# Constants waited for once, the first bias product at the front, and zero matmuls behind it and ahead of five attention stages

**Profile.** How to read it: one execution, slowest core, us unless ns; L and a number is a source line. 1 busy time by engine, 2 the same in 40 slices (tenths; PEclk the granted TensorE clock), 3 DMA queues, 4 the chain that set the end, 5 groups by cost and what they waited for, 6 DMA issues and landing times.

```text
span 95.3 us, 2004 instructions; the slowest of 8 cores (90.3 to 95.3 us)
## 1 busy us (share of the span) xinstructions
PE 83.5 (88%) x608; PEld 69.4 (73%) x608; DVE 70.3 (74%) x274; ACT 63.7 (67%) x204; POOL 11.9 (12%) x21
## 2 busy tenths in 40 slices
PE   5923997999999899999999999998599994999960
PEld 1303795899899799999999998776268873866720
DVE  1049659258799994856987979775968999999980
ACT  1504260158698959887867777473996899999910
POOL 3005799200000000000020000220020000000000
PEclk9997599999999999999999999999966999999999
DMA  2698996000000000000000000000000000002022
GB/s 20 227 254 159 292 415 256 6 0 0 10 0 0 3 0 0 0 7 0 0 0 0 0 0 7 3 0 0 3 0 0 0 7 0 0 0 65 0 86 80
DMA packets 2602, 4.53 MB, mean 48 GB/s; under 512 B 416, under 2 KB 1568, under 8 KB 2592
## 3 DMA queue, kind: packets, MB, share of 16 engines
q1 hardware_dynamic: 2160, 3.88, 13.7%
q10 hardware_dynamic: 432, 0.52, 1.9%
HBM read 3.88 MB, written 0.52 MB: 46 GB/s over the span
## 4 chain that ended last, share of the span: by engine, by line
PE 55%; ACT 18%; DVE 13%; DMA 5%; issue 4%; POOL 1%; DVEq 0%; ACTq 0%
PE gate_ps L496 11%; ACT probs L677 8%; PE gate_ps L531 8%; PE gate_ps L493 6%; DMA xn<-x_nat 5%; ACT gate L648 4%; PE work_ps L444 4%; PE work_ps L463 4%; PE gate_ps L583 3%; PE work_ps L603 2%; PE work_ps L551 2%; PE gate_ps L510 2%; PE gate_ps L571 2%; PE work_ps L571 2%; ACT tanh_c L655 2%
## 5 line engine op out<-in xcount | busy, mean ns | idle before, releaser
L648 ACT ACTIVATE gate<-gate_ps,gate_bias 128x128 f32<-128x128 f32 (+2 forms) x78 | 26.4, 413 | 7.1 <-PE gate_ps L531 4.8
L496 PE MATMUL gate_ps<-h_t,wih 128*128 128x128 f32 (+1 forms) x104 | 17.0, 296 | 0.1
L677 ACT ACTIVATE probs<-probs,neg_max 128x256 f32<-128x256 f32 x32 | 15.9, 511 | 0.6 <-DVE neg_max L849 0.6
L496 PEld LDWEIGHTS gate_ps<-h_t,wih 128*128 128x128 f32 x104 | 14.7, 189 | 0.7 <-issue 0.4
L531 PE MATMUL gate_ps<-h_step,whh 128*128 128x128 f32 (+1 forms) x80 | 12.8, 294 | 0.0
L531 PEld LDWEIGHTS gate_ps<-h_step,whh 128*128 128x128 f32 x80 | 10.8, 190 | 0.8 <-issue 0.3
L655 ACT ACTIVATE tanh_c<-cell 128x256 f32<-128x256 f32 (+2 forms) x22 | 7.8, 360 | 3.1 <-DVE cell L781 2.1
L404 POOL TENSOR_TENSOR rstd<-veps,minus_half 128x2 f32<-128x2 f32 x4 | 2.8, 690 | 51.4 <-DVE veps L704 51.4
L444 PE MATMUL work_ps<-adjt,h_nat 128*128 128x256 f32 x12 | 4.1, 475 | 3.3 <-ACT h_nat L627 3.3
L677 ACT ACTIVATION_READ_ACCUMULATOR probs<-probs,neg_max 128x1 f32 x32 | 6.5, 203 | 0.0
L849 DVE CUSTOM_DVE_ANT_0 probs<-work_ps,mask 128x256 f32<-128x256 f32 x16 | 6.0, 420 | 0.0
(11 more groups left out here) (140 smaller groups left out, 194.0 us busy)
## 6 DMA issues: line engine op xcount, KB each, us to landing
wih<-wih_t SPq DMA_DIRECT2D x2, 512.0 KB, 9.5
whh<-whh_t SPq DMA_DIRECT2D x1, 512.0 KB, 10.5
xt<-x_t SPq DMA_DIRECT2D x1, 512.0 KB, 10.8
out<-y_t SPq DMA_DIRECT2D x4, 128.0 KB, 1.8
adjt<-adj_t ACTq DMA_DIRECT2D x1, 256.0 KB, 5.5
xn<-x_nat SPq DMA_DIRECT2D x2, 128.0 KB, 5.5
xn<-x_nat ACTq DMA_DIRECT2D x2, 128.0 KB, 6.3
gcn<-gcn_w SPq DMA_DIRECT2D x1, 256.0 KB, 6.5
```

The costliest lines, as they stand in the source:

```text
L496: last = mm(gate_ps[s][:, part, at:at + n], wih[:, p - 1, g, :], window(s, i), start=first, stop=FIRST[i], skip_group_check=True)
L648: nc.scalar.activation(gate[:, s, i % 2, g, 0:n], gate_ps[s][:, part, at:at + n], ACT.Tanh, bias=gate_bias[:, p - 1, g:g + 1], scale=(1.0 ...
L677: last = nc.scalar.activation(probs[:, s, stage[2], qt, :], probs[:, s, stage[2], qt, :], ACT.Exp, scale=-1.0, bias=neg_max[:, s, b, qt, h ...
```

**Starting point.**

| what | value |
|---|---|
| median of 3 runs, slowest core | 96.96 us (96.95 to 97.36) |
| profiled execution, span of its slowest core (core 7) | 95.3 us |
| span and mean granted TensorE clock, core 0 | 94.5 us, 1.000 |
| span and mean granted TensorE clock, core 1 | 90.3 us, 1.000 |
| cores 2, 3, 4, 5, 6 | 94.5, 93.0, 93.9, 93.6, 93.9 us; clock 0.964 to 0.982 |
| core 7, mean granted clock | 0.964 |
| core 7, busy PE, DVE, ACT | 83.5, 70.3, 63.7 us |
| core 7, DMA of the first xn on the chain | 5.23 us |

**Task.**

```python
h = relu(layernorm(x))
# graph block 0: two graph convolutions, then an LSTM over windows of p = 1..4 nodes
h = relu(adj @ (h @ Wg0 + bg0))
h = relu(adj @ (h @ Wg1 + bg1))
for p in 1, 2, 3, 4:
    last = lstm_last(Wih[p-1], Whh[p-1], bih[p-1] + bhh[p-1], windows_of_p_nodes(h))
    h[:, last node of each window] = last
x = x + h
# graph block 1: masked attention, 4 heads of 32
q, k, v = split(relu(layernorm(x)) @ W)
out = softmax(q @ k.T / sqrt(32) + mask(adj)) @ v
x = x + out
```

**Change tried.** The stage B0 moves to the front of TensorE's order and multiplies a tile of ones with `adj` in place of the repeated bias; VectorE then scales the row sums with the bias column (B0c leaves ScalarE). Three matmuls of zeros (`zr`) follow B0. Up to four zero matmuls stand ahead of five attention stages, between the claim of the stage's bank and the wait for its input. Waits on data that is loaded or made once are kept only at the first stage that needs them, and MX loses its memset of `wait_carrier`. A zr takes its place in the rotation of the banks.

```diff
 ORDER = { "tensor": [
-        ("G1", 0, 0), ("B0", 0), ("G2", 0, 0), ("G1", 0, 1), ("C1", 0), ...
+        ("B0", 0), ("zr", 0, 3), ("G1", 0, 0), ("G2", 0, 0), ("G1", 0, 1), ("C1", 0), ...
 "scalar": [
-        ("LC", 0, 0), ("LC", 0, 1), ("Z", 0, 0), ("B0c", 0), ("LC", 1, 1), ("LC", 1, 0), ...
+        ("LC", 0, 0), ("LC", 0, 1), ("Z", 0, 0), ("LC", 1, 1), ("LC", 1, 0), ...
 "vector": [
-        ..., ("LB", 0, 1), ("LA", 1, 1), ("LA", 1, 0), ("LB", 1, 1),
+        ..., ("LB", 0, 1), ("LA", 1, 1), ("B0c", 0), ("LA", 1, 0), ("LB", 1, 1),
...
+ZEROS = {
+    ("Q", 1, 0): 4, ("PT", 0, 6): 2, ("T1", 1, 1): 1, ("T2", 1, 1): 1, ("S", 1, 1): 4,
+}
+def leads(engine, stage, belongs):
+    return stage == next(x for x in ORDER[engine] if belongs(x))
...
+            def zeros(use, dst):
+                for _ in range(ZEROS.get(use, 0)):
+                    mm(dst, warm[:, 0:P], warm[:], start=True, stop=True)
...
-            pe.wait_ge(ident_ready, 1)
             for stage in ORDER["tensor"]:
+                if name == "zr":
+                    dst = claim(stage)
+                    for _ in range(stage[2]):
+                        mm(dst, warm[:, 0:P], warm[:], start=True, stop=True)
                 elif name == "B0":
                     pe.wait_ge(adj_t_in, 16)
-                    pe.wait_ge(gcn_w_in, 16)
+                    pe.wait_ge(ones_ready, 1)
-                        last = mm(dst, bg0_rep, adjt[:, st, :], ...)
+                        last = mm(dst, ones[:], adjt[:, st, :], ...)
...
                 elif name in ("Q", "K"):
-                    pe.wait_ge(qkv_w_in, 16)
+                    dst = claim(stage)
+                    zeros(stage, dst)
                     pe.wait_ge(*was_read(("T2", s, part)))
+                    if leads("tensor", stage, lambda x: x[0] in ("Q", "K", "V")):
+                        pe.wait_ge(qkv_w_in, 16)
...
                 elif name == "S":
+                    zeros(stage, claim(uses_of(stage)[0]))
...
                 elif name == "PT":
+                    dst = claim(stage)
+                    zeros(stage, dst)
                     pe.wait_ge(probs_ready[s], ordinal("scalar", ("EX", s, stage[2])))
-                    dst = claim(stage)
...
-                if name == "B0c":                                 # scalar
-                    nc.scalar.activation(minus_bias0[:], bank_of(use)[:, 0:T], ACT.Copy, scale=-1.0)
+                elif name == "B0c":                               # vector
+                    dve.wait_ge(*was_filled(use))
+                    dve.wait_ge(gcn_w_in, 16)
+                    ts(minus_bias0[:], bank_of(use)[:, 0:T], bg0_col, -1.0, ALU.mult, ALU.mult).then_inc(*release(use))
...
                 elif name == "MX":
-                    dve.wait_ge(mask_ready, 1)
                     dve.wait_ge(*was_filled(use))
-                    nc.vector.memset(wait_carrier[:, n:n + 1], 0.0)
+                    if leads("vector", stage, lambda x: x[0] == "MX"):
+                        dve.wait_ge(mask_ready, 1)
```

More of the change, by code:

```diff
@@ L195, in bank_uses @@
         if stage[0] == "x" and stage[2] == 0 and stage[1] not in before_gates:
-            before_gates[stage[1]] = [use for bank, use in free if bank in gates and use is not None]
+            before_gates[stage[1]] = [use for bank, use in free if bank in gates and use is not None and use[0] != "zr"]
             free = [x for x in free if x[0] not in gates]
@@ L199, in bank_uses @@
             bank, last = free.pop(0)
-            count[bank] = count.get(bank, 0) + 1
+            count[bank] = count.get(bank, 0) + (use[0] != "zr")
             table[use] = (bank, count[bank], last)
@@ L224, in graph_block @@
         warm, table_warm = sb("warm", [P, BANK], BF16), sb("table_warm", [P, 1])
-        minus_half = sb("minus_half", [P, TILES])
+        minus_half, ones = sb("minus_half", [P, TILES]), sb("ones", [P, P])
         xn = sb("xn", [P, STREAMS, TILES, D])
@@ L228, in graph_block @@
         adjt = sb("adjt", [P, HALF_T, T])
-        gcn = sb("gcn", [P, 4, D])
-        wg0, bg0_rep, wg1, bg1_rep = (gcn[:, n, :] for n in range(4))
+        gcn = sb("gcn", [P, 3 * D + 1])
+        wg0, wg1, bg1_rep, bg0_col = gcn[:, 0:D], gcn[:, D:2 * D], gcn[:, 2 * D:3 * D], gcn[:, 3 * D:3 * D + 1]
         wih, whh = sb("wih", [P, MAX_SKIP, 4, P]), sb("whh", [P, MAX_SKIP - 1, 4, P])
@@ L268, in graph_block @@
         neg_max, prob_sum, sum_rec = (sb(n, [P, STREAMS, SB, HALF_T, HEADS]) for n in ("neg_max", "prob_sum", "sum_rec"))
-        wait_carrier = sb("wait_carrier", [P, STREAMS * UNITS])
         probs_t = sb("probs_t", [P, STREAMS, SB, HEADS, HALF_T * T])
@@ L279, in graph_block @@
             sem(n) for n in ("adj_q_in", "wih_in", "wih_rest_in", "whh_in", "whh_rest_in", "lstm_b_in", "qkv_w_in"))
-        warm_ready, zeroed, ident_ready = (sem(n) for n in ("warm_ready", "zeroed", "ident_ready"))
+        warm_ready, ones_ready, zeroed, ident_ready = (sem(n) for n in ("warm_ready", "ones_ready", "zeroed", "ident_ready"))
         bias_step, gate_bias_ready, mask_ready = sem("bias_step"), sem("gate_bias_ready"), sem("mask_ready")
@@ L317, in was_read @@
             bank, n, _ = USES[use]
-            return read[bank], sum(1 for other, (b, m, _) in USES.items() if b == bank and m <= n and other[0] != "G4")
+            return read[bank], sum(1 for other, (b, m, _) in USES.items() if b == bank and m <= n and other[0] not in ("G4", "zr"))
         def window(s, i, columns=h_t):
@@ L412, in claim @@
                 last = USES[use][2]
-                if last is not None:
+                if last is not None and last[0] != "zr":
                     pe.wait_ge(*was_read(last))
                 return bank_of(use)
+            def zeros(use, dst):
+                for _ in range(ZEROS.get(use, 0)):
+                    mm(dst, warm[:, 0:P], warm[:], start=True, stop=True)
             pe.wait_ge(warm_ready, 1)
@@ L419, in _ @@
                 mm(gate_ps[1][:, 1, :], warm[:, 0:P], warm[:], start=True, stop=True)
-            pe.wait_ge(ident_ready, 1)
             for stage in ORDER["tensor"]:
                 name, s = stage[:2]
-                if name == "B0":
+                if name == "zr":
+                    dst = claim(stage)
+                    for _ in range(stage[2]):
+                        mm(dst, warm[:, 0:P], warm[:], start=True, stop=True)
+                elif name == "B0":
                     pe.wait_ge(adj_t_in, 16)
-                    pe.wait_ge(gcn_w_in, 16)
+                    pe.wait_ge(ones_ready, 1)
                     dst = claim(stage)[:, 0:T]
                     for st in range(HALF_T):
-                        last = mm(dst, bg0_rep, adjt[:, st, :], start=st == 0, stop=st == HALF_T - 1)
+                        last = mm(dst, ones[:], adjt[:, st, :], start=st == 0, stop=st == HALF_T - 1)
                     last.then_inc(*fill(stage))
@@ L439, in _ @@
                     b = stage[2]
-                    pe.wait_ge(adj_t_in, 16)
                     pe.wait_ge(h0_ready[s], ordinal("scalar", ("LC", s, b)))
@@ L447, in _ @@
                     b = stage[2]
-                    pe.wait_ge(gcn_w_in, 16)
                     pe.wait_ge(*was_read(("G1", s, b)))
+                    if leads("tensor", stage, lambda x: x[0] == "G2"):
+                        pe.wait_ge(gcn_w_in, 16)
                     mm(claim(stage)[:, 0:T], wg0, z_t[:, s, batch_columns(b)], start=True, stop=True).then_inc(*fill(stage))
@@ L474, in _ @@
                             pe.wait_ge(*was_read(use))
-                    if p == 1:
+                    leads_step = leads("tensor", stage, lambda x: x[:3] == ("x", s, i))
+                    if p == 1 and leads_step:
                         pe.wait_ge(h2_hi_ready[s], ordinal("scalar", ("H2", s, k)))
-                    elif p == 2:
+                    elif p == 2 and leads_step:
                         pe.wait_ge(h_ready[s], k + 1)
-                    elif k == 0:
-                        pe.wait_ge(wih_rest_in, 16)
+                    elif p > SPLIT_P and k == 0 and leads_step:
                         pe.wait_ge(h_ready[s], i)
+                        if leads("tensor", stage, lambda x: x[0] == "x" and STEPS[x[2]][0] > SPLIT_P):
+                            pe.wait_ge(wih_rest_in, 16)
                     if p <= SPLIT_P:
-                        pe.wait_ge(w_step, split_no(p - 1))
+                        if leads("tensor", stage, lambda x: x[0] == "x" and STEPS[x[2]][0] == p):
+                            pe.wait_ge(w_step, split_no(p - 1))
                         weights = [(w_hi, 0), (w_lo, 0)]
                         if not FIRST[i]:
-                            pe.wait_ge(lower_ready[s], ordinal("vector", ("hl", s, k)))
+                            if leads_step:
+                                pe.wait_ge(lower_ready[s], ordinal("vector", ("hl", s, k)))
                             weights += [(w_hi, 1)]
@@ L503, in _ @@
```

(61 more changed lines are left out.)

**Predicted.** The prediction took the head to be bound by TensorE at its lower rate and the attention by ScalarE. Sum: 96.96 - 1.2 (head) - 0.8 (attention zeros) - 0.2 (memsets, waits) = 94.8 us, range 93.6 to 96.0.

**Outcome.** The kernel now needs 1.4% less time.

| | kernel before | changed kernel |
|---|---|---|
| median, us | 96.95 (96.78 to 97.36, 4 runs) | 95.91 (95.48 to 96.19, 4 runs) |
| ratio to before | | 0.9859, 95% interval 0.9815 to 0.9904 |
| span of the slowest core in the profiled run | 95.3 us | 94.2 us |
| cores whose clock row fell below 0.9 between 6 and 14 us | 2, 3, 5, 7 | none |
| cores whose clock row fell below 0.9 between 66 and 74 us | 2, 4, 6, 7 | none |

The ratio is worth 1.4 us (0.0141 x 96.95). In the later sessions some executions, of the kernel before above all, were disturbed on one die; the ratios leave them out, the medians do not, so the ratios are what is compared between kernels.

What follows compares the result with a forecast made beforehand.

Steps and rivals of the forecast that it cites:

- the one that the prediction put first: Head, TensorE path at its lower rate: moving B0 before h0 is ready gains 1.2 us of a 2.35 us ceiling.
- The clock holds in the head once B0 stands in front: Head, TensorE: B0 with three zero matmuls leaves it idle about 1 us instead of over 3, so the clock should hold.
- The head gains 1.2 us: Head, up to G4: 1.2 us counted of a 2.35 us ceiling, because VectorE takes over B0c and keeps the bias work.
- a risk that the prediction named: Head, VectorE: GpSimd's splitting of the weights can hold up its bias work; no separate size given.
- What the head wins is kept, for TensorE is nearly full up to the end of the LSTM: From G4 to the end of the LSTM: TensorE is nearly full, so the head's gain, counted as 1.2 us, is kept.
- Waits and memsets bring 0.2 us: The 16 memsets dropped from MX and the waits dropped give perhaps 0.2 us.
- The attention's zeros bring 0.8 us on the maximum over the cores: Attention: preventing core 7's clock fall wins about 0.8 us; core 0 becomes slowest, so the maximum falls by 0.8 us.
- Zeros ahead of stages that wait anyway are free: Zero matmuls ahead of waiting stages cost nothing; where one overruns its wait it costs some tenths.
- Slower, if B0 and the zeros run at the low rate and push G1 back: Head: seven matmuls near 3 us delay G1, H1 starts no earlier, attention zeros delay scores: about 97.6 us; slower, chance 0.04.

**Why the prediction was right in its direction and too large.**

The prediction was 94.8 us, 2.2 us below the kernel before; the ratio of the runs is worth 1.4 us and the medians lie 1.0 us apart. **The main cause of the gain is not the one that the prediction put first.** The cuts of waits on constants and of the memset in MX, which it priced at 0.2 us, gave a ratio of 0.9907 (0.9859 to 0.9956) alone, 0.9 us of the 1.4, and in the traces they shortened the LSTM by 0.5 to 0.6 us and the attention by 0.36 us on cores that kept their clock. The new head alone, with B0 and three zero matmuls at the front, gave 0.9951 (0.9876 to 1.0026), about 0.5 us, which cannot be told from nothing. The intervals of the two overlap, so it is the traces that rank them: the cut waits shorten these stretches on every core, and of what the new head won about half was lost again in the LSTM. That the measured 95.91 us lies 0.1 us inside the upper end of the forecast's range (93.6 to 96.0) is luck: the cut waits brought 0.7 us more than their price, against 1.1 us of costs that the sum left out. With the waits at 0.2 us the time would have been near 96.6 us, an estimate from these numbers.

- *The clock holds in the head once B0 stands in front.* Right for most cores. The first G1 took 2.05 us on core 7 before and 1.03 us after; it took 2.04 or 2.05 us on five of eight cores before and 1.03 to 1.13 us on seven after, and no clock row fell in the head in the profiled run of the changed kernel. The Trainium skill, TensorE: Matmul & The Clock Gate, What's actually happening, says that the low rate is the default and that activity releases it; the traces of core 7 agree, and without the three zeros, B0 alone kept G1 at 1.03 to 1.13 us on all cores. The zeros of the head were not seen to add anything. It is no guarantee: on core 6, where B0 started only at 6.38 us, B0 took 2.08 us, the zeros 1.49 and G1 1.38, and with VectorE's bias work moved ahead of H1, which leaves B0 and the zeros where they are, the clock fell in the head on two cores.
- *The head gains 1.2 us.* Right in size from the landing of the inputs, but not in the time of the slowest core. From the third batch's statistics to G4 core 7 took 8.23 us before and 6.83 after, 1.40 us less. But these statistics began 0.74 us later (8.53 and 9.27 us), so G4 started 0.66 us earlier (16.76 to 16.10). H1, which had waited for TensorE, now waited for VectorE: on seven of eight cores it started 1.65 us after the start of the last batch's statistics, where it had taken up to 3.4 us. On core 7 the input of the third batch landed at 9.24 us on the chain, and B0c (0.48 us) stood between two statistics. Then VectorE ran into GpSimd, a risk that the prediction named. A gate_bias instruction of 0.17 us took 1.20 us while GpSimd ran w_lo, and the two ended within 0.03 us of each other. The five cores with such an instruction need about 1.0 us more from the last statistics to G4 than the two free ones; three cores of the kernel before had one too. With the bias work put ahead of H1 the longest gate_bias instruction of a core took 0.17 to 0.61 us. The Trainium skill, SBUF — State Buffer, Who interferes with whom, calls the port pair that the two engines share an exclusive lock, which a tensor_scalar can need in its two-port mode: "Whoever issues first gets the shared pair for the whole instruction". The trace agrees, as w_lo started at 12.98 us, gate_bias at 13.08, and they ended together.
- *What the head wins is kept, for TensorE is nearly full up to the end of the LSTM.* This step failed. The new zr takes a turn in the rotation of the banks, and shifts G1 of the last batch from a work bank to a gate bank. The first x must wait for the copy that empties this bank: 0.52 us of waiting and a slower start (0.71 us for four matmuls against 0.47). With the zeros put outside the rotation alone, the stretch from G4 to the last gate activation fell from 50.6 to 49.9 us on all cores. So 0.74 us went back, half of the 1.40 us and more than the 0.66 us by which G4 came earlier on the slowest core.
- *Waits and memsets bring 0.2 us.* This term was the worst sized: 0.9 us. A second wait ahead of a gate activation left 0.09 us between the end of its matmuls and its start, against 0.02 us with one, and there are many such hand-offs on a path through three engines. How much of the 0.9 us is of this kind was not counted.
- *The attention's zeros bring 0.8 us on the maximum over the cores.* Half right. The clock did not fall, and the stretch to the last exponential went from the 21.1 us of four cores to 20.2 us on all. But by then the cut waits had brought it to 19.85 us where the clock held, so the zeros save 1.2 us on a core that falls and cost 0.4 us on all. Without them the ratio was 0.9868 (0.9773 to 0.9964), like that of the whole change.
- *Zeros ahead of stages that wait anyway are free.* Wrong for Q. Its bank is claimed only when ScalarE has read the last gates, and that wait ended last: its input had been ready. All four zeros (1.04 us) lay on the path, and ScalarE idled 0.39 us.
- *Slower, if B0 and the zeros run at the low rate and push G1 back.* Its first half came true on core 7: B0 took 1.67 us for its four matmuls where it takes 1.03 at the full rate, and G1 started 0.9 us after its input was ready, against 0.14 us before. The second half did not: H1 waited for VectorE, and the delay was absorbed.

For a core with its clock held, the stretch from the start of G4 to VectorE's last operation can be summed: 75.4 us before, less 0.9 for waits and memsets, plus 0.7 for the shifted banks, plus 0.4 for Q's zeros, gives 75.6 us; the changed kernel has 75.7 us. For a core whose clock fell in the attention, the 76.3 us of before become 75.7. The gain of the slowest core is thus 0.7 us in the head and 0.6 us behind it, and the cut waits pay for most of the two new costs.

**What to carry to other kernels.**

Where three engines hand small pieces to each other, count the waits ahead of each instruction: here a second wait, on something long done, stood for 0.07 us of a hand-off (0.09 against 0.02). Filler work must not take part in a rotation of buffers, and it belongs where its stage waits for its input, not where it waits for its buffer: look at which of the two waits ended last. When one engine is made faster, look at what runs next to the engine that takes over the path, here a tiny VectorE instruction under a long GpSimd one.

**What the hardware showed that was not expected.**

- The granted clock in the rows does not always tell the rate. On core 0 of the kernel before, the rows from 6 to 14 us say 1.00, but the first G1 took 2.04 us for its four matmuls, where it takes 1.03 to 1.13 us on seven cores of the changed kernel. The ten matmuls of the warm-up also started 0.43 us apart under a clock of 1.00, while three zeros of the same size took 0.81 us in all after B0 on core 7 of the changed kernel. Durations of equal matmuls are the safer sign.
- In the profiled runs TensorE's clock fell in the attention on nine of the 32 cores of the four kernels without zeros there (four, one, two and two of eight) and on none of the 32 of the four kernels with them. Ahead of the fall TensorE had been loosely filled: on core 7 of the kernel before, 2.49 us of the 4 from 66 to 70 us, before the clock stood at 0.50 from 70 to 72 us. But core 0 of the same run, whose G4 started within 0.02 us of core 7's, was also busy 2.49 us from 66 to 70 us, and its clock rows stayed at 1.00. What decides which core falls stays open.
- The landing of the inputs moves the cores against each other by more than the change did: the statistics of the third batch began between 6.4 and 9.5 us over the cores of the eight traces. Whether the new layout of the weights delays them stays open: the two kernels with the old layout had 6.9 to 8.5 and 7.3 to 9.0 us, the changed kernel 6.9 to 9.3.
